# A two-layer graph network with mixtures of experts: expert results are scattered to rows ordered by choice and token, and read back with plain loads

## The chip, the core and the metric

The kernel runs on one core of one Trainium2 chip. A core has engines with an instruction stream each: TensorE (PE), VectorE (DVE), ScalarE (ACT), GpSimd (POOL) and SyncE (SP). They meet through semaphores. DMA transfers are issued by SP, ACT and POOL and are carried out by 16 DMA engines. The metric is the device time of one execution in microseconds (us); a kernel's time is the median of three runs.

## The reference

625 nodes with 256 features go through two layers. `x` is added to at every stage:

```
xn = layernorm(x)
x  = x + rgcn(xn, src, dst, edge_type) + linear_attention_block(xn)        # layer 0
x  = x + moe0(layernorm(x))          # 8 experts, H=1024, gelu, top 2 of 8
xn = layernorm(x)
x  = x + graph_conv(xn, 20625 edges: sums and maximum of bases[src] by dst) + lambda_layer(xn)   # layer 1
x  = x + moe1(layernorm(x))          # 64 experts, H=512, relu, top 2 of 64
```

For each token a mixture (MoE) takes the two experts with the largest logits, runs the token through both, `h = act(xt @ W1[e] + b1[e])` and `y = h @ W2[e] + b2[e]`, and adds the two `y` with weights from a softmax over the two logits. All data are float32. The graph convolution needs the degree of each node (the count of edges that end in it) and, for the maximum, the place at which each node's run of edges ends.

## The kernel before

The 625 nodes are five tiles of 125 partitions (`NT`, `TP`). Each engine has its own stream, written out by hand in program order; waits on semaphores are the only coupling. Nothing is scheduled by a planner, so what stands first in a stream runs first on that engine. `keep_running(n, bank)` puts n matmuls of zeros into PE's stream, which fill its time between pieces of work.

**Around MoE 0.** The router multiplies the normalised tokens with the router weights (`router`, L1059), DVE finds the two largest logits of each token in two rounds of MAX8 and FIND_INDEX8 (L2055, L2058), PE counts the place of each token within its expert (`slots`, L1068, L1071), and DVE makes from that a list of 1250 (choice, token) pairs in blocks of 128 rows, a block belonging to one expert. `place` turns the list over on PE (L1082), so that column b of `spots` holds the tokens of block b. There are at most 17 blocks (`NBLK`); 14 (`NFULL`) run always, three more in a branch. The tokens themselves are stored in DRAM first (`xn_rows`, L559). For each block POOL gathers 128 rows with an indirect DMA (`gather_rows`, L695) and loads the second weights, SP loads the first weights (L566, L569); PE turns the block, multiplies (L1159 hidden, L1173 result); ACT stores the 128 rows of the result to block b of `fys` in DRAM (L1585).

**After MoE 0.** POOL fetches each token's two results with ten indirect gathers of 125 rows (`fetch`, L702), by the index `get`. In that time PE multiplies the second biases with the gates (`expert_bias`, L1092, L1101), counts the degrees as 25 products with a single column (L1203) and the ranks of the runs (L1207 to L1211). Then DVE adds all results, normalises all five tiles, and PE, DVE and ACT turn, project (L1228, and L1233 for a turned copy) and store the bases to DRAM (`btab`, L1613), each step over all five tiles before the next. POOL's gathers of messages from `btab` (L754, 104 of them) and the message products on PE (L1306) with their running maximum on DVE (L2436) follow.

**MoE 1.** 64 experts in 32 pairs; a pair is 128 rows, 64 for each expert (`CAP`). ACT stores the tokens to DRAM; router, slots and `place` run as above. Each pair needs 1 MB of first and 1 MB of second weights, held in a ring of 7 pairs (`RING`). The ring's first fill is issued by SP; from pair 7 on SP loads the first weights (L650, waits until the hidden product of the pair seven before is done) and POOL the second ones (L776, waits for that pair's result), between its gathers:

```
for s in range(E1 // 2):
    if s >= 4:
        pool.wait_ge(s_xT, s - 3)
    gather_rows(xe[s % 4], 1, s, xe_loaded[s % 4])
    if s < RING:
        continue
    pool.wait_ge(s_y, s - RING + 1)
    pool.dma_start(ew[s % RING][1], w2v[s]).then_inc(ew2_more[s % RING], 16)
```

PE turns a pair (L1420), makes the hidden product (L1431) and, of the pair before, the result (L1454); ACT copies the result and stores it to `ys`, 128 rows in one piece (L1661). At the end POOL waits for all stores, fetches ten times 125 rows (L781), DVE adds them tile by tile (L2544, L2546) and SP stores the output (L661).

## Time and profile before

| what | value |
|---|---|
| median of 3 runs | 920.56 us (919.55 to 924.03) |
| the profiled execution's own time | 924.12 us |
| span of its trace | 922.4 us |
| PE busy | 745.4 us, 81% |
| DVE busy | 480.3 us, 52% |
| POOL busy | 220.5 us, 24% |
| ACT busy | 159.8 us, 17% |
| DMA moved | 148.60 MB, mean 161 GB/s |
| mean granted TensorE clock | 0.927 |
| share of the chain that ended last: PE, DVE, DMA | 53%, 19%, 13% |
| its largest single entry | DMA big<-xn_rows,spots, 11% |

The stages of the span: layer 0's graph and attention work until about 317 us, MoE 0's router until 346, its blocks until 454, the way to layer 1's messages until 502, messages, layer 1's other work and MoE 1's router until 726, the 32 pairs until 898, and the end until 922. In rows of the trace a line is one of kernel.py; `ps` is PSUM, `big` and `arena` are memories shared by many tiles, `picks` and `scr` small scratch. A row "x5" holds five instructions, and its time is their sum. In square brackets stands how long the engine stood idle before the row, and what ended that.

### The profile page before, as it was taken

Reading aid. Unit: us, or ns where it says so; the run is one execution under the profiler, and the core shown is the slowest. Engines: PE = TensorE matmul, PEld = TensorE weight load, DVE = VectorE, ACT = ScalarE, POOL = GpSimd, SP = SyncE. Lnnn points to the kernel's source line nnn. Section 1 sums busy time; section 2 is a strip of 40 time slices with the busy share of each in tenths; the row PEclk is TensorE's granted clock in tenths of the full one; section 3 lists DMA queues with packets and bytes.
Section 4 is the critical chain, followed back from the end, with each engine's and each line's share of the span. In section 5 each row is a group of like instructions: output and inputs, shape, how many; then the busy total and the mean of one; then the engine's idle time right before and its main releaser. Section 6 shows DMA issues by size and latency. Waiting matters only on the chain.

```text
span 922.4 us, 13877 instructions
## 1 busy us (share of the span) xinstructions
PE 745.4 (81%) x5128; PEld 531.8 (58%) x5128; DVE 480.3 (52%) x1158; ACT 159.8 (17%) x351; POOL 220.5 (24%) x235
## 2 busy tenths in 40 slices
PE   2456867998999788999988888877877799887891
PEld 1344655887888538999765656543434354443440
DVE  7436888847557561111155266788687533222233
ACT  0311311322400003222200022211100021111110
POOL 4000000000000001222141777775200333233205
PEclk9988979999999978999969999987999999999995
DMA  3450100000000055999463355675356599999923
GB/s 106 91 164 1 53 1 1 2 1 2 1 2 1 2 195 181 320 322 327 145 186 116 110 146 166 174 188 140 88 200 239 170 379 412 410 410 409 408 93 85
DMA packets 84531, 148.60 MB, mean 161 GB/s; under 512 B 11355, under 2 KB 57285, under 8 KB 84456
## 3 DMA queue, kind: packets, MB, share of 16 engines
q1 hardware_dynamic: 57592, 85.66, 27.2%
q0 software_dynamic: 18560, 54.56, 17.7%
q10 hardware_dynamic: 8304, 7.39, 2.3%
q8 instruction: 45, 0.74, 0.3%
q14 instruction: 30, 0.25, 0.1%
HBM read 128.25 MB, written 19.31 MB: 160 GB/s over the span
## 4 chain that ended last, share of the span: by engine, by line
PE 53%; DVE 19%; DMA 13%; issue 3%; POOL 2%; DVEq 1%; ACT 1%; POOLq 0%; ACTq 0%; SPq 0%
DMA big<-xn_rows,spots 11%; PE ps L1159 6%; PE ps L1173 5%; PE ps L979 5%; PE ps L1306 5%; PE ps L1005 4%; PE ps L853 4%; DVE arena L1686 3%; PE ps L1431 3%; PE ps L1454 3%; DVE arena L2436 2%; PE ps L964 2%; PE ps L952 2%; PE ps L1007 2%; DVE ya L1686 2%
## 5 line engine op out<-in xcount | busy, mean ns | idle before, releaser
L695 POOL DMA_INDIRECT big<-xn_rows,spots x46 | 45.1, 981 | 495.8 <-DVE spots L2093 383.7
L1005 PE MATMUL ps<-big 125*128 125x144 bf16 x825 | 93.0, 239 | 14.4 <-issue 7.7
L1686 DVE TENSOR_TENSOR arena<-arena,ps 125x400 f32 x110 | 58.0, 527 | 77.9 <-PE ps L1007 62.3
L1005 PEld LDWEIGHTS ps<-big 125*128 125x128 bf16 x825 | 83.4, 106 | 19.7 <-DVE big L1686 9.0
L1007 PE MATMUL ps<-big 125*128 125x64 bf16 x825 | 90.9, 203 | 0.0
L1007 PEld LDWEIGHTS ps<-big 125*128 125x128 bf16 x825 | 81.1, 104 | 6.8 <-issue 4.2
L1686 DVE TENSOR_TENSOR big<-ps,b1cols 128x512 f32<-128x512 f32 x32 | 22.1, 692 | 110.3 <-PE ps L1440 110.3
L809 PE MATMUL ps<-zerob 128*128 128x512 bf16 x322 | 78.8, 402 | 0.9 <-DVE ends L2253 0.9
L2436 DVE TENSOR_TENSOR_SCAN arena<-arena,ps 128x512 f32<-128x512 bf16 (+1 forms) x41 | 51.6, 1258 | 40.9 <-PE ps L1324 34.1
L1306 PE MATMUL ps<-arena,kept 125*128 125x512 bf16 (+1 forms) x225 | 56.6, 411 | 17.6 <-DVE arena L2436 15.9
L754 POOL DMA_INDIRECT mixw<-btab,srcs x56 | 55.6, 992 | 45.6 <-issue 45.0
L1962 DVE TENSOR_SCALAR big<-iota,srcf 125x640 bf16<-125x640 f16 x165 | 58.0, 381 | 0.0
L1159 PE MATMUL ps<-big,arena 128*128 128x128 f32 x448 | 55.3, 284 | 2.3 <-DVE big L2183 2.3
L1159 PEld LDWEIGHTS ps<-big,arena 128*128 128x128 f32 x448 | 54.9, 201 | 3.4 <-issue 2.8
L809 PEld LDWEIGHTS ps<-zerob 128*128 128x128 bf16 x322 | 32.7, 103 | 39.9 <-issue 7.3
L754 POOL DMA_INDIRECT kept<-btab,srcs x48 | 49.0, 1022 | 16.2 <-issue 14.3
L1530 ACT COPY picks<-big 125x624 bf16<-125x624 bf16 x55 | 37.9, 708 | 83.1 <-DVE big L1686 82.7
L1173 PE MATMUL ps<-arena,big 128*128 128x256 f32 x224 | 50.7, 380 | 0.0
L1306 PEld LDWEIGHTS ps<-arena,kept 125*128 125x128 bf16 x225 | 22.5, 106 | 48.2 <-DVE arena L2436 18.5
L1454 PE MATMUL ps<-arena,big 128*64 128x256 f32 x384 | 46.6, 386 | 1.3 <-issue 1.3
L1431 PE MATMUL ps<-arena,big 128*64 128x512 f32 x192 | 46.5, 605 | 0.4 <-DVE big L2523 0.4
L1173 PEld LDWEIGHTS ps<-arena,big 128*128 128x128 f32 x224 | 41.5, 190 | 5.4 <-DMA arena<-in_L_ffn_W_dram 0.4
(385 smaller groups left out, 1192.0 us busy)
## 6 DMA issues: line engine op xcount, KB each, us to landing
arena<-in_L_ffn_W_dram SPq DMA_DIRECT2D x45, 1024.0 KB, 9.2
arena<-in_L_ffn_W_dram POOLq DMA_DIRECT2D x31, 1024.0 KB, 14.8
rtab<-arena SPq DMA_DIRECT2D x40, 256.0 KB, 3.6
arena<-new_node SPq DMA_DIRECT2D x40, 128.0 KB, 3.4
rows<-in_L_ffn_W_dram SPq DMA_DIRECT2D x4, 1024.0 KB
turned<-in_L_ffn_W_dram SPq DMA_DIRECT2D x4, 1024.0 KB, 16.0
ys<-big ACTq DMA_DIRECT2D x32, 128.0 KB, 7.2
mixw<-in_L_ffn_W_dram POOLq DMA_DIRECT2D x3, 1024.0 KB, 26.7
```

The costliest lines, as they stand in the source:

```text
L754: pool.indirect_dma_start(fetched[i][:, 4 * h + j, :], None, btab.ap(), bass.IndirectOffsetOnAxis(ap=srcs[:, c:c + 1].bitcast(U32), axis=0 ...
L809: pe.matmul(ps[:, bank, :], zerob[:, 0:128], zerob[:, :], start=True, stop=True)
L1005: pe.matmul(psflat[:, at:at + K2 * WIN], ohs[:, s, u, t * TP:t * TP + 128], pieces[:, 0:K2 * WIN], start=first and t % 2 == 0, stop=False, ...
L1007: m = pe.matmul(psflat[:, at + K1 * WIN:at + K2 * WIN], ohs[:, s, u, t * TP:t * TP + 128], pieces[:, K2 * WIN:KC * WIN], start=False, stop ...
L1159: m = pe.matmul(ps[:, 2 + 2 * (c % 2) + h, m_ * 128:(m_ + 1) * 128], fw1[:, c % 2, k, (4 * h + m_) * 128:(4 * h + m_ + 1) * 128], fxT[:, c ...
L1173: m = pe.matmul(ps[:, 6 + c % 2, 0:D], fh[:, c % 2, k, :], fw2[:, c % 2, k, :], start=(k == 0), stop=(k == 7))
L1306: m = pe.matmul(ps[:, 6 + b % 2, 0:n], split[:, t, k, :], onehot[:, i % 2, t, h * MB:h * MB + n], start=(k == 0 and t == 0), stop=(k == 2 ...
L1431: m = pe.matmul(ps[64 * e:64 * e + 64, 2 + s % 2, :], xeT[:, s % 2, k, 64 * e:64 * e + 64], ew[s % RING][0][:, e, k * H1:(k + 1) * H1], st ...
L1454: m = pe.matmul(ps[64 * e:64 * e + 64, 6 + s % 2, 0:D], hact[:, s % 2, k, 64 * e:64 * e + 64], ew[s % RING][1][:, e, k * D:(k + 1) * D], s ...
L1686: return v.tensor_tensor(out, p, q, op)
L1962: return v.tensor_scalar(ohs[:, s, u, :], iota16[0:EP, :], col, None, ALU.is_equal)
L2436: v.tensor_tensor_scan(runs[:, b % 2, 0:n], arep[:, b % 4, 0:n], ps[:, 6 + b % 2, 0:n], runs[:, (b - 1) % 2, MB - 1:MB] if b else -3e38, A ...
```

## The change

- **Where results go.** `place` makes a second list, `goes`: for each row of a block, choice * 625 + token, and for a row that no token uses an index of 1250 or more. POOL stores a block or pair with an indirect DMA to those rows (`scatter_rows`), with a bound of 1249, beyond which a row is not written. ACT stores no results any more. The tokens in `xn_rows` stand twice, so that the same number picks them there; they are stored in two pieces. The first 1250 rows of `ys` are zeroed by ACT early in the kernel.
- **How they come back.** SP reads them with ten plain loads of 125 rows (`load_results`), a semaphore for each tile; POOL fetches nothing.
- **POOL and SP in MoE 1.** SP issues both weights of a pair; POOL gathers and scatters.
- **Between the router and the blocks of MoE 0** now stand degrees (ten wide products of ones), ranks, the turning of the gates and the products with the second bias. Two of `keep_running`'s calls behind the router and slots are gone there, and small ones added.
- **One round** of MAX8 and FIND_INDEX8 serves both choices; a scan gives the blocks' ends in place of seven adds; the casts to `get` are gone.
- **After MoE 0** each tile is added, normalised, turned and projected by itself (`add_tiles`, `project_tiles`, `keep_tiles`); ACT copies what is turned and the bases; the turned copy of the bases is made only in the branch that needs it.
- **Branches** (more blocks; unsorted lists; crowded experts) are read where an engine waits, and the blocks stand in both arms of the first.

The diff, cut to its core:

```diff
--- before.py
+++ after.py
...
+            def load_results(results):
+                for t in range(NT):
+                    for k in range(2):
+                        sp.dma_start((ya, yb)[k][:, t, :], results.ap()[k * N + t * TP:k * N + (t + 1) * TP, :]
+                                     ).then_inc(y_tile[t][0], 16)
+
+            load_results(fys)
...
             for s in range(RING, E1 // 2):
                 sp.wait_ge(s_h, s - RING + 1)
                 sp.dma_start(ew[s % RING][0], w1v[s]).then_inc(ew1_loaded[s % RING], 16)
+                sp.wait_ge(s_y, s - RING + 1)
+                sp.dma_start(ew[s % RING][1], w2v[s]).then_inc(ew2_more[s % RING], 16)
             crowded = sp.value_load(overi[0:1, 0:1], min_val=0, max_val=1)
+
+            def fetch_results():
+                for q in range(3):
+                    sp.wait_ge(y_stored[q], 16 * ((E1 // 2 + 2 - q) // 3))
+                load_results(ys)
...
-            def fetch(results):
-                for k in range(2):
-                    for t in range(NT):
-                        pool.indirect_dma_start((ya, yb)[k][:, t, :], None, results.ap(),
-                                                bass.IndirectOffsetOnAxis(ap=get[:, k, t:t + 1], axis=0)
-                                                ).then_inc(y_got[k], 16)
+            def scatter_rows(results, src, col, sem_):
+                pool.indirect_dma_start(results.ap(), bass.IndirectOffsetOnAxis(ap=goes[:, col:col + 1], axis=0), src,
+                                        None, bounds_check=2 * N - 1, oob_is_err=False).then_inc(sem_, 16)
...
+            def store_block(b):
+                pool.wait_ge(b_y_out, b + 1)
+                scatter_rows(fys, fy[:, b % 2, :], b, fy_stored[b % 2])
...
+                    if b == 1:
+                        pool.wait_ge(spots_out, 2)
                     if b > b0:
                         second_weights(b - 1)
+                    if b >= b0 + 3:
+                        store_block(b - 3)
+                store_block(b1 - 2)
+                store_block(b1 - 1)
...
+            def store_pair(s):
+                pool.wait_ge(s_y_out, s + 1)
+                scatter_rows(ys, ye[:, s % 3, :], s, y_stored[s % 3])
+
             for s in range(E1 // 2):
                 if s >= 4:
                     pool.wait_ge(s_xT, s - 3)
                 gather_rows(xe[s % 4], 1, s, xe_loaded[s % 4])
-                if s < RING:
-                    continue
-                pool.wait_ge(s_y, s - RING + 1)
-                pool.dma_start(ew[s % RING][1], w2v[s]).then_inc(ew2_more[s % RING], 16)
-            for q in range(3):
-                pool.wait_ge(y_stored[q], 16 * ((E1 // 2 + 2 - q) // 3))
-            for t in range(NT):
-                for k in range(2):
-                    pool.indirect_dma_start((ya, yb)[k][:, t, :], None, ys.ap(),
-                                            bass.IndirectOffsetOnAxis(ap=get[:, k, t:t + 1], axis=0)
-                                            ).then_inc(y_tile[t][0], 16)
+                if s == 4:
+                    pool.wait_ge(spots_out, 4)
+                if s >= 6:
+                    store_pair(s - 6)
+            for s in range(E1 // 2 - 6, E1 // 2):
+                store_pair(s)
...
+            def degrees(s0, s1):
+                pe.wait_ge(adj_ready, 5)
+                for s in range(s0, s1):
+                    for n0, n1 in ((0, 512), (512, N)):
+                        m = pe.matmul(ps[0:TP, 3 + n0 // 512, 0:n1 - n0], ones[0:TP, 0:TP], adjT[:, s, n0:n1],
+                                      start=(s == 0), stop=(s == NT - 1))
+                if s1 == NT:
+                    m.then_inc(p_mm, 1)
...
-            keep_running(14, 5)
+            degrees(0, 3)
+            keep_running(4, 5)
             turn(ya, norm_ready, 3)
             keep_running(4, 5)
             turned()
             router(E0, wr0, xT2)
+            degrees(3, NT)
             slots(E0)
...
+            def most():
+                place(NBLK, 1)
+                keep_running(6, 5)
+                bias_turn(E0)
+                ranks()
+                keep_running(2, 5)
+                bias_products(E0, b2e0)
+                pe.wait_ge(p_out, 2)
+                keep_running(4, 6)
+                run_blocks(0, NFULL)
...
-            def store_block(s, c):
-                act.wait_ge(b_y_out, no(s, c, 1))
-                n_ = no(s, c, 0)
-                act.dma_start(fys.ap()[bass.ds(n_ * 128, 128), :], fy[:, c % 2, :]).then_inc(fy_stored[c % 2], 16)
...
+            def keep_turned(t):
+                act.wait_ge(tr_mm, turns["tiles"] + t + 1)
+                nc.scalar.copy(xnT[:, :, t * TP:(t + 1) * TP],
+                               ps[:, 4 + t % 2, 0:KD * TP].rearrange("p (c n) -> p c n", c=KD)).then_inc(tr_copied, 1)
+
+            def keep_bases(t):
+                act.wait_ge(c_mm, t + 1)
+                nc.scalar.copy(bas[:, t, 0:DB], ps[0:TP, t % 2, 0:DB]).then_inc(g_out, 1)
+                act.wait_ge(g_out, bases_kept + t + 1)
                 act.dma_start(btab.ap()[t * TP:(t + 1) * TP, :], bas[:, t, 0:DB]).then_inc(btab_stored, 16)
+
+            def keep_tiles():
+                for t in range(NT):
+                    sqrt_of(rstd[:, t:t + 1], rstd[:, t:t + 1], 7 + t)
+                    if t:
+                        keep_bases(t - 1)
+                    keep_turned(t)
+                keep_bases(NT - 1)
...
+                if held_by is None:
+                    m = v.tensor_copy(spot_of[:, :, 2, 0:nb], cols)
...
+                dve.wait_ge(spot_mm, 2 * count - 1)
...
+                done(v.scalar_tensor_tensor(out=spot_part[:, 0:nb], in0=ps[:, 7, E1 // 2:E1 // 2 + nb], scalar=float(TP),
+                                            in1=spot_part[:, 0:nb], op0=ALU.mult, op1=ALU.add))
+                dve.wait_ge(spot_mm, 2 * count)
+                done(v.tensor_scalar(empty[:, 0:nb], ps[:, 2, 0:nb], -1.0, 1.0, ALU.mult, ALU.add))
+                done(tt(empty[:, 0:nb], empty[:, 0:nb], nowhere[:, 0:nb], ALU.mult))
+                tt(goes[:, 0:nb], empty[:, 0:nb], spot_part[:, 0:nb], ALU.add).then_inc(spots_out, 1)
+                dve.wait_ge(spots_out, 2 * count)
...
-            done(v.tensor_copy(blkend[:, :], blocks[:, :]))
-            for e in range(1, E0):
-                done(tt(blkend[:, e:e + 1], blkend[:, e:e + 1], blkend[:, e - 1:e], ALU.add))
+            done(v.tensor_tensor_scan(blkend[:, :], ones[0:TP, 0:E0], blocks[:, :], 0.0, ALU.mult, ALU.add))
...
+            def add_result(t):
+                dve.wait_ge(y_tile[t][0], y_tile[t][1] + 32)
+                for k in range(2):
+                    done(v.scalar_tensor_tensor(out=x[:, t, :], in0=(ya, yb)[k][:, t, :],
+                                                scalar=gate[:, t, 2 + k:3 + k], in1=x[:, t, :], op0=ALU.mult,
+                                                op1=ALU.add))
+                done(v.bn_stats(stats[:, t, :], x[:, t, :]))
+                done(v.bn_aggr(mv[:, t, :], stats[:, t, :]))
+                done(v.tensor_scalar(rstd[:, t:t + 1], mv[:, t, 1:2], EPS, None, ALU.add))
+                v.reciprocal(rstd[:, t:t + 1], rstd[:, t:t + 1]).then_inc(var_ready, 1)
+                nsq[0] += 1
+
+            def normalise_tile(t):
+                dve.wait_ge(rstd_ready, first_root + t + 1)
+                v.tensor_scalar(xn[:, t, :], x[:, t, :], mv[:, t, 0:1], rstd[:, t:t + 1], ALU.subtract, ALU.mult
+                                ).then_inc(norm_ready, 1)
+                nnorm[0] += 1
...
+            def add_tiles():
+                for t in range(NT):
+                    add_result(t)
+                    normalise_tile(t)
+                    ntr[0] += 1
+                    if t:
+                        keep_weights(t - 1)
+                keep_weights(NT - 1)
+                dve.wait_ge(norm_ready, nnorm[0])
+                dve.wait_ge(g_out, bases_kept + NT)
+                done(v.tensor_copy(split[:, :, 0, :], bas[:, :, 0:DB]))
+                done(tt(left, bas[:, :, 0:DB], split[:, :, 0, :], ALU.subtract))
+                done(v.tensor_copy(split[:, :, 1, :], left))
+                tt(split[:, :, 2, :], left, split[:, :, 1, :], ALU.subtract).then_inc(split_ready, 1)
+                dve.wait_ge(split_ready, 1)
...
```

**POOL in MoE 1.** Before, from the sixth gather of token rows on (`xn_rows`, indexed by `spots`), the stream reads:

```order
L695 DMA big<-xn_rows,spots 128x256 [waits s_xT] x4
L776 DMA arena<-in_L_ffn_W_dram 128x2x1024 [waits s_y]
L695 DMA big<-xn_rows,spots 128x256 [waits s_xT]
L776 DMA arena<-in_L_ffn_W_dram 128x2x1024 [waits s_y]
L695 DMA big<-xn_rows,spots 128x256 [waits s_xT]
L776 DMA arena<-in_L_ffn_W_dram 128x2x1024 [waits s_y]
```

After, at the same place (`ys` is the table of results, `goes` its index):

```order
L735 DMA big<-xn_rows,spots 128x256 [waits s_xT]
L735 DMA big<-xn_rows,spots 128x256 [waits s_xT,spots_out]
L735 DMA big<-xn_rows,spots 128x256 [waits s_xT]
L740 DMA ys<-big,goes 5346x256 [waits s_y_out]
L735 DMA big<-xn_rows,spots 128x256 [waits s_xT]
L740 DMA ys<-big,goes 5346x256 [waits s_y_out]
```

The load of second weights (L776) behind each gather is gone from this stream, and a scatter (L740) stands there. The load now stands on SP, behind that of the first weights.

**PE from the router of MoE 0 to the first block.** Before, behind the router (L1059): zeros (L809), slots (L1068, L1071), zeros, `place` (L1082), zeros, and the first block's turn (L1108, L1147):

```order
L809 MATMUL ps<-zerob 128x512 x10
L1068 MATMUL ps<-picks,trib 125x40 [waits r_out]
L1071 MATMUL ps<-picks,onesb 125x40
L1071 MATMUL ps<-picks,onesb 125x32
L1071 MATMUL ps<-picks,onesb 125x24
L1071 MATMUL ps<-picks,onesb 125x16
L1071 MATMUL ps<-picks,onesb 125x8
L809 MATMUL ps<-zerob 128x512 x28
L1082 MATMUL ps<-kept 128x2x17 [waits spot_ready]
L1082 MATMUL ps<-kept 128x2x17 x9
L809 MATMUL ps<-zerob 128x512 x18
L1108 MATMUL ps<-zerob 128x1 [waits fx_loaded0]
```

After: router (L1103), two slabs of the degrees (L1112), slots (L1130, L1133), the branch, `place` for both lists (L1143, L1148), and then:

```order
L853 MATMUL ps<-zerob 128x512 x6
L1157 MATMUL ps<-ident,picks 8x125 [waits r_out]
L1157 MATMUL ps<-ident,picks 8x125 x4
L1119 MATMUL ps<-cnt,tri 125x5 [waits p_out]
L1121 MATMUL ps<-cnt,ones 125x4
L1121 MATMUL ps<-cnt,ones 125x3
L1121 MATMUL ps<-cnt,ones 125x2
L1121 MATMUL ps<-cnt,ones 125x1
L1124 MATMUL ps<-ones,unsorted 1x1
L853 MATMUL ps<-zerob 128x512 x2
L1166 MATMUL ps<-b2e,weights 125x256 [waits r_out]
L1166 MATMUL ps<-b2e,weights 125x256 x4
```

Between `place` and the first block now stand the gates' turning (L1157), the ranks (L1119 to L1124) and five products with the biases (L1166), with six and two zeros; four more zeros follow ahead of the first block's turn. The 10, 28 and 18 zeros of before are gone.

**DVE after the last block of MoE 0.** Before, the adds of all five tiles (L2219), then statistics and the rest of the norm of all five:

```order
L2219 SCALAR_TENSOR_TENSOR x<-ya,gate,x 125x256 [waits y_got0,p_out]
L2219 SCALAR_TENSOR_TENSOR x<-ya,gate,x 125x256 x4
L2219 SCALAR_TENSOR_TENSOR x<-yb,gate,x 125x256 [waits y_got1,dve_step]
L2219 SCALAR_TENSOR_TENSOR x<-yb,gate,x 125x256 x4
L1721 BN_STATS stats<-x 125x6 [waits dve_step]
L1721 BN_STATS stats<-x 125x6 x4
L1724 BN_AGGR mv<-stats 125x2 [waits dve_step]
L1724 BN_AGGR mv<-stats 125x2 x4
L1708 TENSOR_SCALAR rstd<-mv 125x5 [waits dve_step]
L1709 RECIPROCAL rstd<-rstd 125x5 [waits dve_step]
L1730 TENSOR_SCALAR xn<-x,mv,rstd 125x256 [waits rstd_ready]
L1730 TENSOR_SCALAR xn<-x,mv,rstd 125x256 x4
```

After, one tile's rows, which come five times (`y_got1` stands for the semaphore of the second tile's loads):

```order
L2369 SCALAR_TENSOR_TENSOR x<-ya,gate,x 125x256 [waits y_got1]
L2369 SCALAR_TENSOR_TENSOR x<-yb,gate,x 125x256 [waits dve_step]
L2372 BN_STATS stats<-x 125x6 [waits dve_step]
L2373 BN_AGGR mv<-stats 125x2 [waits dve_step]
L2374 TENSOR_SCALAR rstd<-mv 125x1 [waits dve_step]
L2375 RECIPROCAL rstd<-rstd 125x1 [waits dve_step]
L2380 TENSOR_SCALAR xn<-x,mv,rstd 125x256 [waits rstd_ready]
L1783 TENSOR_TENSOR weights<-ps,bcomb 125x96 [waits c_mm]
```

A tile's add now waits for that tile's two loads alone, and its statistics and norm follow before the next tile's add.

## Rows read from the trace of the kernel before

**Rows 1.** Windows: stretch, us; busy of each engine (instructions); granted clock, DMA share, GB/s.
```profile
324.50:330.00 5.50, 5.34 (x19) 2.08 (x18) 4.17 (x41) 0.00 (x0) 0.00 (x0) 0.53 0.33 115
502.00:640.00 138.00, 110.67 (x556) 74.15 (x555) 90.16 (x117) 24.10 (x41) 104.59 (x104) 0.91 0.56 151
750.00:875.00 125.00, 106.46 (x676) 56.10 (x674) 33.58 (x68) 21.68 (x45) 37.73 (x44) 0.99 1.03 410
```

**Rows 2.** Chain of waits, MoE 1: start us, us, what released it.
```profile
771.91 22.51 DMA big<-xn_rows,spots
...
844.76 22.47 DMA big<-xn_rows,spots
```

**Rows 3.** Timeline of PE in MoE 1: start us, us, what, [idle before <-releaser].
```profile
735.46 1.94 PE L1431 MATMUL ps<-arena,big 128*64 128x512 f32 x8
...
739.97 1.94 PE L1431 MATMUL ps<-arena,big 128*64 128x512 f32 x8
...
782.12 0.51 PE L1420 MATMUL ps<-ident,big 128*128 128x128 f32 x2 [1.70 <-DMA big<-xn_rows,spots]
```

**Rows 4.** Timeline of POOL, MoE 1.
```profile
782.90 0.97 POOL L695 DMA_INDIRECT big<-xn_rows,spots  x1 [4.72 <-PE ps L1420]
783.84 0.79 POOL L776 DMA_DIRECT2D arena<-in_L_ffn_W_dram  x1
789.10 0.99 POOL L695 DMA_INDIRECT big<-xn_rows,spots  x1 [4.47 <-PE ps L1420]
```

**Rows 5.** POOL's gathers into tile big (both MoEs): issue to landing.
```profile
DMA to landing us min/median/max: 3.1/9.5/24.2
```

**Rows 6.** Timeline of all engines, the end.
```profile
897.66 0.37 ACT L1659 COPY big<-ps 128x256 f32<-128x256 f32 x1 [3.53 <-PE ps L1454]
...
900.65 1.24 POOL L781 DMA_INDIRECT ya<-ys,get  x1 [30.84 <-DMA ys<-big]
...
918.92 0.48 DVE L2546 SCALAR_TENSOR_TENSOR x<-yb,gate,x 125x256 f32<-125x256 f32 x1
```

**Rows 7.** Timeline of all engines, from the last block to the edges of layer 1.
```profile
454.80 0.34 ACTq L1585 DMA_DIRECT2D fys<-big  x1
...
462.43 10.35 PE L1203 MATMUL ps<-ones,arena 125*125 125x1 f32 x50 [0.51 <-DVE x L1686]
...
472.30 1.20 POOL L702 DMA_INDIRECT yb<-fys,get  x1 [0.30 <-issue]
...
477.02 2.07 DVE L2219 SCALAR_TENSOR_TENSOR x<-ya,gate,x 125x256 f32<-125x256 f32 x5
...
481.22 1.74 DVE L1721 BATCH_NORM_STATS2 stats<-x 125x6 f32<-125x256 f32 x5
...
484.15 1.70 DVE L1730 TENSOR_SCALAR xn<-x,mv,rstd 125x256 f32<-125x256 f32 x5 [0.28 <-ACT rstd L1483]
...
496.13 0.52 DVE L2272 CAST kept<-yb 125x640 bf16<-125x640 f32 x1
...
502.33 0.96 POOL L754 DMA_INDIRECT mixw<-btab,srcs  x1 [28.83 <-issue]
```

**Rows 8.** Chain of waits, the last store of btab.
```profile
498.00 2.82 DMA btab<-yb
```

**Rows 9.** Timeline of all engines, before the blocks of MoE 0.
```profile
323.62 0.29 SPq L559 DMA_DIRECT2D xn_rows<-xn  x1
...
330.68 1.32 DVE L1686 TENSOR_TENSOR big<-big 125x1 f32<-125x1 f32 x7
...
345.96 0.18 PE L1108 MATMUL ps<-zerob 128*128 128x1 bf16 x1 [1.50 <-DMA big<-xn_rows,spots]
...
347.62 6.65 PE L1159 MATMUL ps<-big,arena 128*128 128x128 f32 x32 [1.20 <-DVE big L2183]
...
355.68 3.81 PE L1159 MATMUL ps<-big,arena 128*128 128x128 f32 x32 [1.14 <-DVE big L2183]
```

**Rows 10.** Timeline of PE, slots of MoE 1.
```profile
710.92 0.35 PE L1068 MATMUL ps<-picks,trib 125*125 125x320 bf16 x1 [1.81 <-DVE picks L1686]
```

523 lines of the change are left out of this document (283 added, 240 removed).

## The prediction, made before the changed kernel ran

> **What bounds the kernel now.** I read the page's table first (PE busy 81%, DVE 52%), then the chain of waits, then windows and timelines of the stages that the change touches. PE leads the chain, but the single largest entry, 11% of the span, is no engine: it is the gather of token rows in MoE 1. It stands there four times, from 771.91 to 867.2, the first and the last 22.5 us each [rows 2]. The reader is to see what such a gather waits for. POOL issues one in 0.97 us and right behind it 1 MB of second weights in the same queue [rows 4]; the next gather lies behind that megabyte. In this stretch the DMA engines are full: share 1.03, 410 GB/s [rows 1]. Issue to landing is 3.1 us at best, 24.2 at worst [rows 5]. PE waits for it at each pair [rows 3], so that a pair takes 6.2 us (the distance of two gathers, 782.90 and 789.10), where earlier pairs took 4.51 (735.46 to 739.97).
>
> The other stages: from 502 to 640 POOL is busy 104.59 of 138 us with 104 gathers [rows 1], and with some 0.30 us of issue between two, as between the fetches [rows 7], it is never free: nothing but its start moves that stretch. Between the last block of MoE 0 (its store 454.80) and the first of those gathers (502.33) lie 47.5 us in which no weight of the model moves: the ten fetches, issued one after another until 472.30, and then each step over all five tiles [rows 7]. The end is alike: the last result is copied at 897.66, fetches begin at 900.65, and the last add stands at 918.92 [rows 6].
>
> All durations are from the profiled execution of 924.12 us, 3.6 above the median of 920.56. I sum against 924.12 and take 3.6 off at the end.
>
> **Before the blocks of MoE 0.** Removed from DVE: a second round of maxima, as in MoE 1 some 1.8 us [rows 10], which the two slabs of degrees on PE may take up, and seven adds of 1.32 us together [rows 9], for which one scan of some 0.2 comes. Added to DVE: some eight small operations of 0.2 us, the degrees' product with the identity and its sum (625 columns each, 1 us each at the rate of an add of 256 columns in 0.41 [rows 7]): the gates come about 5 us after the list `spots`. Behind it PE turns gates, makes ranks and bias products. Only part of this lies beside the first block's gather, which ended PE's wait at 345.96 [rows 9]. I get the first turn at 346 to 350 in place of 345.96 [rows 9]. The tokens' store is now twice as long: 1.28 MB from 323.62 at the 115 GB/s that the window shows [rows 1, 9] take 11.1 us and land near 335, covered by the making of the list (the adds in its middle stand at 330.68, and over 5 us of work follow them); were the list ready at 333, the store would cost the 2 us between. Against the later start: block 0's hidden product took 6.65 us at half clock, block 1's 3.81 [rows 9]. The granted clock was 0.53 in the window ahead [rows 1], at the lower level of 1.2 GHz, and PE now has real work there; if it is at 2.4 GHz when block 0 starts, 2.8 us come back. Sum 0, bounds -3 and +5. The scatters on POOL (14, 1 us each like a gather) and one-hots on DVE lie within block steps of 7.7 us (14 from 347.62 to 454.80 [rows 7, 9]) in which PE is the bound: nothing. The store of zeros lies in layer 0's work, far ahead of its first use, and the branches are read in waits: no term for either.
>
> **After MoE 0.** Gone from the path: fetches, degrees (10.35 us) and ranks, which ended together near 477.02, where the adds begin [rows 7]. Now the scatter of the last block is issued at about 455 and lands 3.1 us later (the best landing of a gather [rows 5]), 458.5. Ten loads of 128 KB follow. No row shows such a load; the nearest is the store of 125 partitions, at 115 GB/s and a DMA share of 0.33 [rows 1]: 1.28 MB then take 11 us, the first tile 2.2 and some 2 of latency, so 462.5. From the other side, at 410 GB/s [rows 1] all ten take 3.1. I take the slow one. By either, DVE binds then: a tile needs two adds (0.41 each), statistics 0.35, three small operations of about 0.17, a root on ACT with its waits 0.5, the norm 0.34, weights 0.25 [rows 7]: about 2.9 us, five tiles 14.5, until 477. The last tile's turn, projection and copies: all five took from 485.85 (end of the norm) to 496.13 (the split), 10.3 us, a fifth is 2.1; some 3 with the waits. The store of its bases lands 2.8 us later [rows 8]. First gather of messages at 483 to 484.5 in place of 502.33: -18, bounds -21 (16 engines, no waits) and -13 (each tile's trip through PE and ACT not overlapped).
>
> **MoE 1's router.** The slots' product waits 1.81 us for DVE's second round [rows 10]; that round goes: -2 with the two casts, bounds -2.5 and 0.
>
> **MoE 1's loop.** The scatter (about 1 us of POOL) replaces a load of 0.79. A gather then has only a 128 KB scatter ahead of it in its queue, and four buffers give it 4 x 4.51 = 18 us before PE turns it. PE's own pace is 4.51 us. Bytes from the first reload on, about 729: 25 pairs of 2.1 MB are 52.4, 28 gathers 3.7, 1250 used rows of results 1.3: 57.4 MB, at 410 GB/s 140 us, the last weights at 870, and PE's last result some 5 us later, 875.5. PE alone: the product at 739.97 is that of the fourth pair [rows 3]; 28 more pairs and one and a half for the last result, at 4.51, give 873. I take 876 against 897.66: -21.5. Bounds: -25 (PE's pace) and -3 (fewer bytes alone, rival a).
>
> The rule that bears on this: the Trainium skill, DMA: Bandwidth & Descriptors, section "Queues, rings and completion order", says that a DMA engine takes turns between the queues that have work, and works through one queue's ring in order. The rows agree as far as they go (22 us behind a megabyte, 3.1 with nothing ahead), and no run here yet shows a gather on a queue of its own beside full weight queues. By it the loop ends at 876; if the length of all queues counted, at some 894.
>
> **The end.** Before, 24.7 us from the last copy (897.66 [rows 6]) to the end of the span (922.4). In the same count the last scatter is issued at 898.3 and lands 3.1 later, 901.4; ten loads at 115 GB/s and 2 of latency, 914.4; the tiles' outputs, 640 KB, go through the same few DMA engines, 5.6 us more: 920.1, 22.4 us after the copy. -2.3, bounds +4 (each of these steps a little later) and -7 (loads on all engines).
>
> Against the plain loads stands a rule of the same page, section "Why a DMA increments its semaphore by 16 and not by 1": a transfer from SP uses as many engines as divide its slowest dimension, so 125 rows use five. The store's 0.33 agrees (5 of 16 is 0.31). At 16 engines the sum would be 8 to 9 us lower.
>
> **Sum.** 0 - 18 - 2 - 21.5 - 2.3 = -43.8; 924.1 - 43.8 = 880.3; less 3.6: **877 us**.
>
> **Rivals.**
> (a) *The loop stays where it is.* The DMA engines are full already (410 GB/s); gathers would then wait among 14 MB of queued weights whatever queue they are in. For it: share 1.03. Against: the first gathers, without weights ahead, and the drained end, where steps are 4.5 us again. Only fewer bytes help then, 2.9 MB of unused result rows (4096 - 1250 of 1 KB), 7 us at most, 3 counted: 924.1 - 18 - 2 - 3 - 2.3 - 3.6 = 895.
> (b) *Loads on all 16 engines.* 1.28 MB in 3.1 us: 7 off the end, 1.5 off the way after MoE 0: 868.
> (c) *The work moved ahead of the blocks is not covered*, and the tiles go through DVE, PE and ACT in turn: +5 and +5: 887.
> (d) *Slower: the scatter is dear on POOL.* An indirect store with a bound shows in no row. For each pair POOL has a gather (1.28 with its issue) and a scatter. The other terms give 22.3 us, so the kernel is slower by 0.5% when the loop ends 27 us later than now, at 924.7, and 31 pairs take (924.7 - 731) / 31 = 6.25 us: when a scatter holds POOL for 5 us or more. At 6 us the loop ends at 731 + 31 x 7.28 = 957, and the time is 957 as well (from it 20 before the loop, to it 22.4 behind, 1.7 around the span, less 3.6). Against it: gathers of 128 rows 0.97 us [rows 4], fetches of 125 rows 1.20 [rows 7].
> (e) *No difference:* the loop gains nothing (scatters in POOL's stream hold gathers back as the weights did), the work ahead of the blocks costs 5, the tiles gain half: 924.1 + 5 - 9 - 3.6 = 916.5.
>
> **Chances.** Forecast 0.52 (its own range 870 to 884); (a) 0.16; (b) 0.12; (c) 0.14; (d) 0.03; (e) 0.03. A difference of 0.5%, 4.6 us, is about what a measurement of this kernel tells from none; by it (a), (b), (c) and the forecast are faster, 0.94, (e) is the same and (d) slower. The range for 8 in 10 takes in all but (d), (e) and the far edges of (a) and (b): 861 to 898.
>
> **What would show it.** In the profile after: no wait of PE for `big<-xn_rows` from 772 on, gathers landing in a few us, pairs of about 4.5 us and DMA at 410 GB/s to the end; scatters of about 1 us on POOL; windows of the loads at a share near 0.33 (or 1 for (b)); one tile in 2.9 us on DVE; the first gather of messages near 483; the first block's turn at 346 to 350 and its hidden product at 3.6 or 6.65 us; some 22 us from the last result to the end. I am wrong if gathers still take over 10 us, or if a scatter takes longer than 2.

## The result and the profile after

The median of four runs is 898.04 us (896.78 to 898.39) against 922.29 us (919.55 to 926.08) for the kernel before, run beside it on the same chip: ratio 0.973, 95% interval 0.969 to 0.977. The change makes the kernel 24 us faster; the forecast's sum was 43.8. The profiled execution took 898.0 us with a span of 896.4 us, against 922.4 before.

| stage | before | after | difference | forecast |
|---|---|---|---|---|
| until DVE's copy of the last block of MoE 0 | 454.34 | 460.04 | +5.7 | 0 |
| from there to the first gather of messages | 47.99 | 34.32 | -13.7 | -18 |
| from there to PE's first product of MoE 1's loop | 225.08 | 223.24 | -1.8 | -2 |
| the loop, first product to last copy | 170.25 | 156.76 | -13.5 | -21.5 |
| last copy to the end of the span | 24.74 | 22.04 | -2.7 | -2.3 |
| sum | 922.4 | 896.4 | -26.0 | -43.8 |

Three terms were missed: the work ahead of the blocks (5.7 us), the way after MoE 0 (4.3) and the loop (8.0). The rows are not equally firm, as the profiles of the experiments below show. The loop repeats within 0.6 us where its code is the same (156.30 to 156.88 in eight profiles). The first row does so only within some 3 us (450.95 in e4 against 454.34 in the kernel before; 458.97 to 462.01 in five kernels with the code of the one after), and the third row reads 221.1 to 226.9 in kernels with the new router and 223.21 in e4, which has the old one.

**The loop.** The long gathers of [rows 2] are gone. POOL's DMAs on the tile `big` (gathers and scatters, both MoEs), where [rows 5] read 3.1/9.5/24.2; count and duration (ns, min/median/max) stand ahead:

```profile
L740 POOL DMA_INDIRECT ys<-big,goes x32: 982/1017/1243, 726.0 to 875.5; - x32
L740 POOL DMA_INDIRECT fys<-big,goes x14: 992/1007/1212, 371.0 to 462.1; - x14
DMA to landing us min/median/max: 2.1/5.8/7.5
```

A scatter holds POOL for 1.02 us and lands about as a gather does. The chain of waits of the kernel after (start, us, what released it), over the whole span:

```profile
462.07 2.24 DMA fys<-big,goes
464.94 3.83 DMA yb<-fys
...
485.09 9.01 DMA btab<-yb
...
794.49 22.44 DMA arena<-in_L_ffn_W_dram
...
818.91 20.54 DMA rows<-in_L_ffn_W_dram
...
848.06 18.64 DMA arena<-in_L_ffn_W_dram
...
875.51 2.15 DMA ys<-big,goes
...
883.33 7.47 DMA yb<-ys
```

In place of gathers the chain holds loads of 1 MB of weights, and a store of `btab` of 9.01 us. What PE waited for between 715 and 880 (us in total, times, longest):

```profile
PE ps L1518 <- DMA arena<-in_L_ffn_W_dram: 7.3, 8, 1.4
PE ps L1518 <- DMA turned<-in_L_ffn_W_dram: 1.4, 1, 1.4
...
PE ps L1518 <- DMA rows<-in_L_ffn_W_dram: 1.0, 1, 1.0
...
PE ps L1507 <- DMA big<-xn_rows,spots: 0.9, 1, 0.9
```

For rows it waits once, 0.9 us; for first weights (L1518 is the hidden product; `turned` and `rows` are other names of ring memory) 9.7 us. PE's timeline shows pairs 4.51 us apart until 811.40 and 5.1 to 6.0 us apart from 816.97 on, the first of these waits:

```profile
816.97 1.94 PE L1518 MATMUL ps<-arena,big 128*64 128x512 f32 x8 [0.98 <-DMA arena<-in_L_ffn_W_dram]
```

The windows, with the columns of [rows 1], among them two of the loop:

```profile
342.00:352.00 10.00, 9.20 (x33) 5.65 (x34) 2.09 (x10) 0.00 (x0) 0.00 (x0) 0.62 0.80 277
...
482.00:486.00 4.00, 3.31 (x19) 1.92 (x19) 1.65 (x6) 0.99 (x4) 0.00 (x0) 1.00 1.03 418
717.00:742.00 25.00, 24.14 (x154) 12.68 (x156) 8.20 (x17) 5.00 (x10) 10.82 (x11) 1.00 0.88 300
743.00:843.00 100.00, 94.83 (x630) 50.88 (x629) 30.49 (x63) 20.00 (x42) 42.06 (x42) 1.00 1.03 402
882.00:886.00 4.00, 0.00 (x0) 0.00 (x0) 1.94 (x4) 0.00 (x0) 0.00 (x0) 0.50 0.34 120
```

The first 25 us of the loop move 300 GB/s (before, 727 to 752: 301), then 402 (before, 753 to 854: 411). SP's issues, and the same stretch in pieces of 5 us, show where the lack lies:

```profile
719.57 0.37 SPq L678 DMA_DIRECT2D arena<-in_L_ffn_W_dram  x1
724.84 0.37 SPq L680 DMA_DIRECT2D arena<-in_L_ffn_W_dram  x1
...
717.00:722.00 5.00, 4.14 (x20) 1.94 (x22) 1.82 (x4) 0.58 (x1) 2.42 (x3) 1.00 0.58 93
722.00:727.00 5.00, 5.00 (x36) 2.59 (x34) 2.03 (x5) 0.96 (x2) 1.40 (x2) 1.00 0.77 266
727.00:732.00 5.00, 5.00 (x36) 2.63 (x34) 1.45 (x3) 0.96 (x2) 2.18 (x4) 1.00 1.08 406
```

The ring is full when the loop starts. The first reload goes out at 719.57, after the first hidden product, and the second only at 724.84, after the first result; until then at most 1 MB of new weights is on its way. From 727 on the rate is mostly 400 (330 from 732 to 737).

**Before the blocks.** PE's timeline of the kernel after, where [rows 9] has the first turn at 345.96 and the first hidden product at 347.62:

```profile
342.59 0.70 PE L1157 MATMUL ps<-ident,picks 125*8 125x125 f32 x5 [1.63 <-DVE picks L1783]
...
345.79 4.62 PE L1166 MATMUL ps<-b2e,weights 8*125 8x256 f32 x10
350.35 1.89 PE L853 MATMUL ps<-zerob 128*128 128x512 bf16 x4
...
352.10 0.67 PE L1211 MATMUL ps<-ident,big 128*128 128x128 f32 x2
353.96 5.74 PE L1225 MATMUL ps<-big,arena 128*128 128x128 f32 x32 [1.20 <-DVE big L2315]
```

The rows for block 0 were gathered from 338.85 on, 1.4 us earlier than before (340.29); PE comes to them at 352.10, behind the bias products (4.62 us) and four zeros (1.89). The clock in the window above is 0.62: PE works, at little over its lower level of 1.2 GHz.

**After MoE 0.** All engines (the sixth row is the last of five stores of bases):

```profile
460.04 0.42 DVE L2324 COPY big<-ps 128x256 f32<-128x256 f32 x1 [3.20 <-PE ps L1239]
...
468.79 0.48 DVE L2369 SCALAR_TENSOR_TENSOR x<-ya,gate,x 125x256 f32<-125x256 f32 x1 [8.33 <-DMA yb<-fys]
...
471.46 0.48 DVE L2369 SCALAR_TENSOR_TENSOR x<-ya,gate,x 125x256 f32<-125x256 f32 x1
...
478.57 0.39 SPq L633 DMA_DIRECT2D arena<-in_L_ffn_W_dram  x1
...
480.03 0.69 SPq L634 DMA_DIRECT2D arena<-in_L_ffn_W_dram  x1
...
485.09 0.26 ACTq L1701 DMA_DIRECT2D btab<-yb  x1
...
494.36 1.00 POOL L799 DMA_INDIRECT mixw<-btab,srcs  x1 [31.29 <-DMA btab<-yb]
```

DVE needs 2.67 us for the first tile (468.79 to 471.46) and 2.83 for each of the next three. From 478.57 SP issues four loads of 1 MB, and at 482 to 486 the DMA engines move 418 GB/s at share 1.03: the last store lies beside these loads, where it stood behind them before (loads issued from 476.67, stores from 496.26).

**The end.** All engines, where [rows 6] has 897.66, 900.65 and 918.92:

```profile
874.36 0.37 ACT L1758 COPY big<-ps 128x256 f32<-128x256 f32 x1 [3.54 <-PE ps L1541]
...
877.73 0.32 SPq L613 DMA_DIRECT2D ya<-ys  x1
...
882.25 0.48 DVE L2678 SCALAR_TENSOR_TENSOR x<-ya,gate,x 125x256 f32<-125x256 f32 x1 [1.70 <-DMA yb<-ys]
...
891.35 0.48 DVE L2680 SCALAR_TENSOR_TENSOR x<-yb,gate,x 125x256 f32<-125x256 f32 x1
```

### The profile page after: what moved, and what is told of

Read it like the earlier page. It is cut to its first block, busy times and chain, and to the rows that moved or that the text cites. A ratio compares the mean times of both kernels' runs of the same rounds, so it can differ in the third digit from the quotient of the medians.

```text
span 896.4 us, 13765 instructions
## 1 busy us (share of the span) xinstructions
PE 724.3 (81%) x5065; PEld 518.2 (58%) x5075; DVE 474.1 (53%) x1110; ACT 164.5 (18%) x366; POOL 224.1 (25%) x237
## 4 chain that ended last, share of the span: by engine, by line
PE 53%; DVE 20%; DMA 11%; issue 3%; SPq 1%; DVEq 1%; ACT 1%; POOL 1%; POOLq 0%; ACTq 0%
PE ps L1225 6%; PE ps L1239 5%; PE ps L1023 5%; PE ps L1386 5%; DMA arena<-in_L_ffn_W_dram 5%; PE ps L1518 4%; PE ps L897 4%; PE ps L1049 4%; PE ps L1541 4%; DVE arena L1783 4%; DVE arena L2568 2%; DMA rows<-in_L_ffn_W_dram 2%; PE ps L1008 2%; PE ps L996 2%; PE ps L1051 2%
## 5 line engine op out<-in xcount | busy, mean ns | idle before, releaser
L853 PE MATMUL ps<-zerob 128*128 128x512 bf16 x257 | 65.2, 405 | 1.6 <-DVE big L2324 0.8
L740 POOL DMA_INDIRECT ys<-big,goes x32 | 32.6, 1018 | 89.5 <-ACT big L1758 87.0
L1518 PE MATMUL ps<-arena,big 128*64 128x512 f32 x192 | 46.5, 605 | 7.5 <-DMA arena<-in_L_ffn_W_dram 7.3
L853 PEld LDWEIGHTS ps<-zerob 128*128 128x128 bf16 x267 | 27.0, 103 | 32.6 <-issue 6.9
## 6 DMA issues: line engine op xcount, KB each, us to landing
turned<-in_L_ffn_W_dram SPq DMA_DIRECT2D x4, 1024.0 KB, 19.6
```

The source lines that it names most:

```text
L853: pe.matmul(ps[:, bank, :], zerob[:, 0:128], zerob[:, :], start=True, stop=True)
L1518: m = pe.matmul(ps[64 * e:64 * e + 64, 2 + s % 2, :], xeT[:, s % 2, k, 64 * e:64 * e + 64], ew[s % RING][0][:, e, k * H1:(k + 1) * H1], st ...
```

## Experiments

Ratios are to the kernel before; after's own is 0.973. All but e4 start from the kernel after. A step is given from copy of the last block (keep) to first gather to first product to last copy.

### e1_bias_late: gates' turning, ranks and bias products behind the blocks

```diff
                 place(NBLK, 1)
-                keep_running(6, 5)
-                bias_turn(E0)
-                ranks()
-                keep_running(2, 5)
-                bias_products(E0, b2e0)
-                pe.wait_ge(p_out, 2)
-                keep_running(4, 6)
+                keep_running(18, 5)
                 run_blocks(0, NFULL)
...
+            pe.wait_ge(b_y_out, NFULL)
+            bias_turn(E0)
+            ranks()
+            bias_products(E0, b2e0)
+            pe.wait_ge(p_out, 2)
+            pe.wait_ge(moe_acc, NT)
```

> The changed kernel with the turning of the gates, the ranks and the bias products of MoE 0 moved behind the blocks, into the wait for the results. Theory A (the work moved ahead of the blocks was not covered there: first block's turn at 352.0 instead of 346.0): the turn comes at 345 +- 1, the blocks end 5 to 7 us earlier, the first tile's add starts at most 1 us later after them than now, and the time is 892 to 894 in place of 898.0. Rival B (that work costs the same wherever it stands): the first tile's add comes as late as before, 897 to 899.

The edit also leaves 6 of the 40 zeros that stand ahead of the tiles. Measured 897.64 us, 0.971 (0.967 to 0.974), no gain. The keep is at 453.83, 6.2 us earlier, as expected, and by the first gather (491.76) 2.6 are left; the first product is at 718.65. PE ahead of block 0, then PE and DVE behind the blocks:

```profile
345.94 0.18 PE L1172 MATMUL ps<-zerob 128*128 128x1 bf16 x1 [2.19 <-DMA big<-xn_rows,spots]
...
466.80 2.34 PE L853 MATMUL ps<-zerob 128*128 128x512 bf16 x5 [7.08 <-issue]
...
467.82 0.48 DVE L2368 SCALAR_TENSOR_TENSOR x<-ya,gate,x 125x256 f32<-125x256 f32 x1 [6.41 <-issue]
```

Without the moved work the rows of block 0 end PE's wait at 345.94: so long a cover has work that stands ahead of it. Behind the blocks both engines stand with nothing to wait for in the profile; of PE's 7.08 us the first 1.7 pass before DVE has added the bias products (461.41), for which this edit makes PE wait. At this place each engine reads a register and takes a branch (are the edges sorted?). In the kernel after, DVE does so within its 8.33 us wait for the loads; here the moved products stand between the blocks and the branch, and it is bare. That the branch is the cause is argued from this place; e5, which moves the products behind it, loses the gap. What the 5 to 6 us consist of no row shows. Behind them, and behind fewer zeros, the tiles pass at half clock:

```profile
470.00:485.00 15.00, 12.54 (x47) 8.66 (x48) 10.00 (x32) 3.21 (x12) 0.00 (x0) 0.52 0.77 284
```

(after: 1.00 in the same window), the projection takes 2.00 us in place of 1.11 and a tile 4.16 in place of 2.83. So the place ahead of the blocks does cost 6 us, but this was no way to get them back; e5 is.

### e2_weights_late: the first two pairs' weights loaded later

```diff
-            for t in range(NT):
-                sp.wait_ge(y_tile[t][0], y_tile[t][1] + 32)
-            for s in range(2):
-                sp.dma_start(ew[s][0], w1v[s]).then_inc(ew1_loaded[s], 16)
-                sp.dma_start(ew[s][1], w2v[s]).then_inc(ew2_loaded[s], 16)
...
+            sp.wait_ge(c_out, 12)
+            for s in range(2):
+                sp.dma_start(ew[s][0], w1v[s]).then_inc(ew1_loaded[s], 16)
+                sp.dma_start(ew[s][1], w2v[s]).then_inc(ew2_loaded[s], 16)
```

> The changed kernel with the loads of the first two weight pairs of MoE 1 (4 MB) moved from behind the result loads to the idle stretch after the messages. Theory A (the last store of btab took 9.0 us because these 4 MB ran beside it): the store lands in 2.8 to 3.5 us, the first gather of messages starts 5 to 6 us earlier, 892 to 893. Rival B (the store is slow by itself, 125 short rows on few DMA engines): it still takes about 9 us, 898. Rival C (the loads collide with the later ones): the store is quick but MoE 1 starts later, 896 to 900.

Measured 889.54 us, 0.961 (0.959 to 0.964). The chain of waits has for the last store of bases:

```profile
488.19 1.95 DMA btab<-yb
```

9.01 us became 1.95. Keep to first gather fell from 34.3 to 28.8 us (461.59 to 490.40), although the last store is issued 1.5 us later behind the keep (26.6 in place of 25.05). The stage behind took 2.1 us less (first product 711.50), which is within what that stage varies by from kernel to kernel. The store did wait beside the weights, and these are not needed before 711.

### e3_w2_on_pool: second weights back in POOL's queue

```diff
                 sp.wait_ge(s_h, s - RING + 1)
                 sp.dma_start(ew[s % RING][0], w1v[s]).then_inc(ew1_loaded[s % RING], 16)
-                sp.wait_ge(s_y, s - RING + 1)
-                sp.dma_start(ew[s % RING][1], w2v[s]).then_inc(ew2_more[s % RING], 16)
...
+                if s >= RING:
+                    pool.wait_ge(s_y, s - RING + 1)
+                    pool.dma_start(ew[s % RING][1], w2v[s]).then_inc(ew2_more[s % RING], 16)
```

> The changed kernel with the second weights of MoE 1 issued by POOL again, between the gather and the scatter. Theory A (a gather waits for what stands ahead of it in its own queue): gathers land after 10 to 24 us again instead of 5.8, PE waits for them in each pair, the loop from the first hidden product to the last copy grows from 157 to about 168 us, 908 to 910. Rival B (the full DMA engines bound the loop in both): loop and time unchanged within 2 us.

Measured 911.59 us, 0.984 (0.979 to 0.989): 13.5 us of the gain are gone. The loop takes 167.73 us in place of 156.76, as expected, but not for the reason expected: gathers land in a median of 7.4 us, scatters of MoE 1 in 14.0, and the chain holds scatters, six entries of 14 to 18 us of which the first is

```profile
753.55 16.43 DMA ys<-big,goes
```

The scatter, not the gather, is late behind the megabyte: ACT may not overwrite one of three result buffers until its scatter has landed, and PE waits for ACT:

```profile
PE ps L1530 <- ACT big L1755: 17.9, 12, 2.0
```

### e4_before_w2_on_sp: the kernel before with that one move

```diff
                 sp.dma_start(ew[s % RING][0], w1v[s]).then_inc(ew1_loaded[s % RING], 16)
+                sp.wait_ge(s_y, s - RING + 1)
+                sp.dma_start(ew[s % RING][1], w2v[s]).then_inc(ew2_more[s % RING], 16)
...
-                if s < RING:
-                    continue
-                pool.wait_ge(s_y, s - RING + 1)
-                pool.dma_start(ew[s % RING][1], w2v[s]).then_inc(ew2_more[s % RING], 16)
```

> The kernel before with one edit, the second weights of MoE 1 issued by SP behind the first ones. Theory A (the queue alone made the loop's gain): the loop falls from 170.2 to 157 to 160 us, gathers land in about 6 us, 908 to 911 against 920 to 922. Rival B (the gain needs the rows that the scatter skips, 2.9 MB): the loop stays at 165 or more, 916 or more.

Measured 913.99 us, 0.989 (0.986 to 0.992), 3 us above what was expected. The loop takes 160.37 us, 9.9 less than before, and the gathers land in

```profile
DMA to landing us min/median/max: 3.1/5.7/7.6
```

So the queue alone is 10 of the loop's 13.5 us. With e3 this is the mechanism forecast: a small transfer is late when it stands behind a megabyte in its own queue.

### e5_bias_split: only the bias products behind the blocks, inside the branch's arm

```diff
-                bias_turn(E0)
                 ranks()
-                keep_running(2, 5)
-                bias_products(E0, b2e0)
+                bias_turn(E0)
...
                 pe.wait_ge(b_y_out, NFULL)
-                keep_running(40, 7)
+                bias_products(E0, b2e0)
+                keep_running(30, 6)
+                pe.wait_ge(moe_acc, NT)
...
-            add_bias_products()
...
             def add_tiles():
+                add_bias_products()
```

> The changed kernel with the ranks and the turning of the gates left ahead of the blocks, and the five bias products with their add moved behind them, into the arm of the branch on unsorted lists, so that the branch is taken in the wait for the results. Theory A (in the first experiment the gain of the earlier blocks was eaten by that branch, 6.4 us idle on DVE and 7.1 on PE, which nothing covered): first turn at 346 to 347, first tile's add 5 to 6 us earlier than in the changed kernel, one tile in 2.8 us; the time is 892 to 894 in place of 898 to 899. Rival B (what follows the blocks is bound by something else, the tile chain or the store of btab beside the weights): the add is earlier and the time unchanged, 896 to 899.

The four zeros behind the products are gone from ahead of the blocks too, and the ranks stand before the gates' turning. Measured 892.79 us, 0.966 (0.964 to 0.969). Block 0 on PE's timeline, and the first add on DVE's:

```profile
346.67 0.67 PE L1211 MATMUL ps<-ident,big 128*128 128x128 f32 x2
...
348.53 5.33 PE L1223 MATMUL ps<-big,arena 128*128 128x128 f32 x32 [1.20 <-DVE big L2315]
...
463.20 0.49 DVE L2368 SCALAR_TENSOR_TENSOR x<-ya,gate,x 125x256 f32<-125x256 f32 x1 [3.67 <-DMA yb<-fys]
```

Block 0 is turned 5.4 us earlier, the keep (454.39) is 5.65 earlier, and the products lie within the wait for the loads, which is still 3.67 us long behind them; no gap stands at the branch. The gain stays until the first product (712.07, 5.5 earlier). The last store of bases still takes 8.85 us: the two losses are separate.

### e6_no_skip: MoE 1's unused rows are written too

```diff
-                                        None, bounds_check=2 * N - 1, oob_is_err=False).then_inc(sem_, 16)
+                                        None, bounds_check=last, oob_is_err=False).then_inc(sem_, 16)
...
-                scatter_rows(ys, ye[:, s % 3, :], s, y_stored[s % 3])
+                scatter_rows(ys, ye[:, s % 3, :], s, y_stored[s % 3], 2 * N + SPARE - 1)
```

> The changed kernel with all 128 rows of a pair written in MoE 1 (bound raised, unused rows go to a spare part of the table): 2.9 MB more. Theory A (DMA bytes bound the loop): 2.9 MB at 402 GB/s are 7.2 us, the loop grows from 156.8 to 162 to 164 us, 904 to 906. Rival B (PE or latency binds it, the DMA engines have slack): within 2 us of the changed kernel.

Measured 901.64 us, 0.976 (0.972 to 0.980), an interval that overlaps that of the kernel after. The loop takes 160.6 us, 3.8 more and so between both expectations, as in e4, where all rows are stored as well. From 744 to 844:

```profile
744.00:844.00 100.00, 91.67 (x608) 49.45 (x606) 29.75 (x62) 19.51 (x41) 40.37 (x41) 1.00 1.03 407
```

2.9 MB at 407 GB/s are 7.1 us. With the skip the rate is 402, which over 58 MB costs 1.8 us; that accounts for part of the missing 3.3, and the rest is open.

### e7_tail_16: results loaded at the end in rows of 112 and 13

```diff
-                load_results(ys)
+                for k in range(2):
+                    rows_of = results_by_tile(ys, k)
+                    for p0, p1 in ((0, 112), (112, TP)):
+                        sp.dma_start((ya, yb)[k][p0:p1, :, :], rows_of[p0:p1]).then_inc(y_all, 16)
...
-                    dve.wait_ge(y_tile[t][0], y_tile[t][1] + 64)
+                    dve.wait_ge(y_all, 64)
```

> The changed kernel with MoE 1's results read by four loads of 112 and 13 rows by five tiles in place of ten of 125 rows. Theory A (125 rows use five of the DMA engines, 112 rows sixteen): the loads land 4 to 5 us after their first issue in place of 13, DVE adds all tiles at once, the end comes 16 to 18 us after the last copy in place of 22, 893 to 895. Rival B (the loads are bound by their issue and latency, not by engines): they land after 10 us or more, and since no tile starts early the end is later, 898 to 902.

Measured 896.22 us, 0.971 (0.968 to 0.973). The end takes 20.3 us in place of 22.0 (873.76 to 894.1); 16 to 18 were expected. The window of the loads:

```profile
879.00:883.00 4.00, 0.00 (x0) 0.00 (x0) 0.95 (x2) 0.00 (x0) 0.00 (x0) 0.55 1.04 275
```

Share 0.34 became 1.04. The Trainium skill, DMA: Bandwidth & Descriptors, section "Why a DMA increments its semaphore by 16 and not by 1", has a transfer use as many engines as divide its slowest dimension: five for 125 rows, all 16 for 112; both windows agree. The gain is smaller than these shares suggest: the loads land 7.7 us after the first issue (13.1 before), but all at once, so that the five tiles' adds, which went along with the loads, now stand behind them.

### e8_split_and_weights_late, e9_four_loads: the edits together

e8 joins e2 and e5; e9 adds e7 to it. Of their diffs:

```diff
+                bias_products(E0, b2e0)
+                keep_running(30, 6)
...
+            sp.wait_ge(c_out, 12)
+            for s in range(2):
...
+                        sp.dma_start((ya, yb)[k][p0:p1, :, :], rows_of[p0:p1]).then_inc(y_all, 16)
```

> The edits of the second experiment and of the bias split together. Theory A (two separate losses of the changed kernel): first gather of messages at 480 to 482 in place of 494.4, 882 to 886. Rival B (they mend the same loss): no better than the better one of the two, 889 to 891.

> The kernel of the eighth experiment (bias split, first weights late) with the end of the seventh (four loads of 112 and 13 rows). Theory A (three separate losses): last copy as in the eighth, end 20.3 us after it, 881 to 883. Rival B (the gains overlap): 883.9 or more.

e8: 883.87 us, 0.959 (0.955 to 0.962), 14 us below after. The keep stands at 451.60, the first gather at 479.16, the first product at 702.39, the loop takes 156.72. The store of bases:

```profile
476.96 1.94 DMA btab<-yb
```

The gains of e2 (8.5 us) and e5 (5.3) add up to 13.8, and 14.2 came. The way from keep to first gather is now 27.6 us, 20.4 less than before. e9: 883.31 us, 0.956 (0.953 to 0.959); the end takes 20.7 us, but the intervals overlap, so the timing does not tell it from e8.

### e10_two_groups, e11_w1_ahead: two groups of loads at the end; first weights issued ahead

e10 has e9's loads in two groups, tiles 0 and 1, then 2 to 4, so that adds begin earlier. e11 issues the next pair's first weights ahead of this pair's second ones, which wait for a later event:

```diff
-                for k in range(2):
+                for q, (t0, t1) in enumerate(((0, 2), (2, NT))):
+                    for k in range(2):
...
-            for s in range(RING, E1 // 2):
+            def first_weights(s):
                 sp.wait_ge(s_h, s - RING + 1)
                 sp.dma_start(ew[s % RING][0], w1v[s]).then_inc(ew1_loaded[s % RING], 16)
+
+            first_weights(RING)
+            for s in range(RING, E1 // 2):
+                if s + 1 < E1 // 2:
+                    first_weights(s + 1)
                 sp.wait_ge(s_y, s - RING + 1)
```

> The same with the loads of the end in two groups, tiles 0 and 1 first, then 2 to 4. Theory A (after the seventh experiment the adds of five tiles, 5 us, stand behind the last landing): the first adds come 2 to 3 us earlier, the end 18 to 19 us after the last copy, 879 to 881. Rival B (eight issues on SP instead of four cost what the overlap gives): 881 to 883.

> The same again with SP's reloads reordered in MoE 1: the first weights of the next pair are issued ahead of the second weights of this one, so that SP does not stand in the wait for a pair's result while a buffer for first weights is free. Theory A (the loop's first 25 us, at 300 GB/s in place of 402, are lost to that wait): the loop falls from 156.7 to 154 to 155.5 us, 878 to 880. Rival B (the ramp is set by PE's pace, not by SP's order): the loop stays within 0.5 us.

e10: 880.53 us, 0.954 (0.950 to 0.957), the end 19.3 us. e11: 878.28 us, 0.950 (0.947 to 0.953), the lowest of all and 2.2% below after. Each interval overlaps that of the run before it, so the times alone do not order e9, e10 and e11; the rows do. e11's loop takes 153.67 us against 156.39 in e10 and no less than 156.30 in the other profiles with the old order; PE's waits for weights in e11 (L1552 is the hidden product there):

```profile
PE ps L1552 <- DMA arena<-in_L_ffn_W_dram: 3.8, 5, 1.2
...
PE ps L1552 <- DMA mixw<-in_L_ffn_W_dram: 0.9, 1, 0.9
...
PE ps L1552 <- DMA kept<-in_L_ffn_W_dram: 0.6, 1, 0.6
```

5.3 us in place of after's 9.7. In the 22.4 us from the first reload on, 345 GB/s are moved in place of 320 in e10. So not only bytes but also the order of issue set the loop's end.

## Why the prediction was right or wrong

- **Before the blocks, forecast 0, measured +5.7: the cover was misjudged.** The working took most of the moved work to lie beside the first block's gather and let faster blocks pay for the rest. The gather covers until 345.94 (e1). The turning of the gates lies under it; the bias products (4.62 us, in the window with a clock of 0.62) and the four zeros behind them (1.89) do not, and PE turns block 0 at 352.10, behind the forecast's own 346 to 350. The blocks paid little: hidden product 0 took 5.74 us, 0.9 less than before, where 2.8 were hoped for. e5 moves the products and the zeros and gets 5.65 us back. The price stands in rival (c), +5, and was the upper bound of the term; it should have been its value, since the products stand behind the gates, which came 4 us after the list, their turning and the ranks.
- **After MoE 0, forecast -18, measured -13.7: one wait mis-sized, by a collision not looked for.** Scatter, loads and DVE's tile came about as worked out (2.24 us; first tile 8.75 us behind the keep, forecast 8.2; 2.67 to 2.83 against 2.9). The last store was priced at the 2.82 us of [rows 8] and took 9.01. The weights of the first two pairs are issued when the tiles' results have landed. Before, the first of them went out 19.6 us ahead of the stores (476.67 and 496.26); the change leaves 6.5 us to the last store (478.57 and 485.09), and 4 MB at the 418 GB/s of that window take 10. e2 removes it (1.95 us), e8 shows that it is separate from the first loss. The rest of the way was shorter than worked out: 20.4 us are won in e8, where nothing collides. No run takes back the plain loads or the order tile by tile alone, so the shares of the parts of this change are not shown.
- **The router, forecast -2:** the slots' product comes 7.41 us after the router's in the kernel after, and 9.54 before, which is the -2; 0.6 us are lost again until the first product. The -1.8 of the table is no evidence for it, as that stage reads the same 223.2 in e4 with the old router.
- **The loop, forecast -21.5, measured -13.5: mechanism right, size off.** Gathers and scatters land in a median of 5.8 us when the weights leave their queue (5.7 in e4), and late when they return to it (e3); rival (a) falls. The Trainium skill (DMA: Bandwidth & Descriptors, "Queues, rings and completion order") says that the DMA engines take turns between queues, and these landings agree. The bytes were right too: from the first reload (719.57) to the landing of the last first weights (866.7) are 147.1 us at 389 GB/s, 57.2 MB, against 57.4 counted. The rate was not. 410 GB/s was applied from the first reload on, while the first 22.4 us run at 324, as reloads are released only one by one by PE's first products; the kernel before starts alike, and a window would have shown it. That is 22.4 x 86 / 410 = 4.7 us. The 400 of the rest in place of 410 is 124.7 x 10 / 410 = 3.0 us more. Together 7.7, against 8.0 missed. So weights are late for the last third, and PE waits 9.7 us for them. Part of that is SP's order of issue (e11, 2.7 us).
- **The end, -2.7 against -2.3:** as forecast, and step by step: scatter landed 3.3 us after the copy (3.7 forecast), loads 13.1 us (13), at a share of 0.34 where the store of [rows 1] had 0.33. Rival (b) falls. By loading on all engines 1.7 us were to be had (e7), 2.7 in two groups (e10), not 7, as the adds lose their overlap.
- **Rivals (d) and (e) fall:** a scatter holds POOL for 1.02 us, not 5, and the loop gained.

The time of 898.04 stands at the very edge of the range, outside the forecast's own 870 to 884: all three misses add time, and each is a transfer or a product that met something else in its new place or at its new time. By number rival (a), 895, came nearest, but by chance: the loop did not stay. Rival (c), +5 and +5, had the size of the first two misses and the mechanism of the first only. With the first two mended, the loads of the end spread and SP's order changed (e11) the time is 878 us. That this is near the 877 forecast is chance too, since its loop takes 153.67 us where 148.75 were forecast.

## What to carry to other kernels

When a step moves earlier, list the transfers that are released by the same event: they move with it, and what ran one after another can then run at once. Small urgent transfers (gathers, scatters, the store that a next stage waits for) belong in another queue or another time than megabytes of weights, and work counted as hidden needs a row that shows room for it. Price a stage's bytes by the windows of that stage, its first part among them.

## What the runs showed that was not expected

- Where each engine reads a register and takes a branch with no wait around it, DVE stood idle for 6.41 us and PE for 7.08, of which 1.7 are a wait for DVE (e1); where a wait covered the place no gap shows (e5). That it is the branch is argued, not shown.
- Leaving out 2.9 MB of writes won 3.8 us of the loop, where their bytes at the rate of that window are 7.1 (e6). The lower rate with skipped rows (402 against 407 GB/s) is 1.8 us of the difference; the rest is open.
- With second weights in POOL's queue the scatters were late rather than the gathers, and stalled PE through ACT's buffers (e3).
- A ring that is full when a loop starts leaves the DMA engines short of work at first: 93 GB/s in the loop's first 5 us and 266 in the next 5, against 402 later. Counted from the first reload on, the slow start is 4.7 of the 8.0 us that the loop missed. Why the DMA share is as high as 0.58 and 0.77 at these rates is open.
